# Emission order of the last twelve weight-quantizing slices in a fused attention and FFN kernel

### What is the reference?

```python
x = x + layernorm(attention(layernorm(x)))        # not touched by the change
# x is now [2, 4096, 2048]; w_gate_up [16384, 2048]; w_proj [2048, 8192]
def ternary_quant(w_fp32, g=64):
    w = bf16(w_fp32); w_g = w.reshape(-1, g)
    scale = clip(mean(abs(w_g), -1), 1e-8)
    q = clip(round(w_g / scale), -1, 1)
    return (q * scale).reshape(w.shape)
def ffn(x):
    gate, up = split(einsum('bsd,hd->bsh', x, ternary_quant(w_gate_up)), 2)
    h = silu(gate) * up
    return einsum('bsh,dh->bsd', rms_norm(h), ternary_quant(w_proj))
x = x + layernorm(ffn(layernorm(x)))
```

### What does the change do?

The emission of a quantizing job is cut into the same three steps as for the first 84 slices: A (load, reduce, Abs, Sign, scales), B1 (compare, product, GpSimd multiply) and B2 (transposes, copy). They take a list of jobs and of sets. For slices 84 to 95 a function `rstep` emits the next step that is due of the next unit, one unit at a time, and it is called six times in each block of the second half: once behind the matmuls, twice behind the add, and three times behind the scaled copies. The jobs, sets and instructions are the same ones.

```diff
+        def emit_qA_g(jobs, sets):
...
         def pump_to(upto):
-            while qnext[0] < min(upto, NSLICE):
-                sid = qnext[0]
-                if sid >= RLIM:
-                    pump_half_b()
-                    jobs = qjobs[sid * 4:(sid + 1) * 4]
-                    emit_quant_wave(jobs[0:2], [2, 3], sid)
-                    emit_quant_wave(jobs[2:4], [2, 3], sid)
-                    qnext[0] += 1
-                else:
-                    pump_half_a()
-                    pump_half_b()
+            while qnext[0] < min(upto, RLIM):
+                pump_half_a()
+                pump_half_b()
+
+        RSETS = [2, 3]
+        rst = {"a": 0, "b1": 0, "b2": 0}
+
+        def runit_jobs(u):
+            sid = RLIM + u // 2
+            o = sid * 4 + (u % 2) * 2
+            return qjobs[o:o + 2], sid
+
+        def rstep():
+            if rst["b2"] < rst["b1"]:
+                jobs, sid = runit_jobs(rst["b2"])
+                emit_qB2_g(jobs, RSETS, sid)
+                rst["b2"] += 1
+            elif rst["b1"] < rst["a"]:
+                jobs, sid = runit_jobs(rst["b1"])
+                emit_qB1_g(jobs, RSETS)
+                rst["b1"] += 1
+            elif rst["a"] < (NSLICE - RLIM) * 2:
+                jobs, sid = runit_jobs(rst["a"])
+                emit_qdma_g(jobs, RSETS)
+                emit_qA_g(jobs, RSETS)
+                rst["a"] += 1
...
             for dc in range(DC):
...
                 pump_half_b1()
+                if hhalf == 1:
+                    rstep()
...
+                    rstep()
+                    rstep()
                     for t in range(TT):
...
+                if hhalf == 1:
+                    rstep()
+                    rstep()
+                    rstep()
                 pump_half_b()
                 pump_to(hhalf * (NSLICE // 2) + 32 + dc + 1 + RING)
```

### Where does the old version spend its time?

One profiled execution on the slowest core, in us unless ns is written; L12 is line 12 of the kernel. 1 busy time (PEld: TensorE's weight loads), 2 busy tenths in 40 slices (PEclk: granted clock), 3 DMA queues, 4 the chain that ended last, 5 costly groups with the idle time before them and its releaser, 6 DMA issues.

```text
span 3597.6 us, 39941 instructions; the slowest of 8 cores (3578.0 to 3597.6 us)
## 1 busy us (share of the span) xinstructions
PE 2361.8 (66%) x12872; PEld 1164.5 (32%) x12872; DVE 2077.2 (58%) x2799; ACT 1577.8 (44%) x1925; POOL 1222.0 (34%) x904
## 2 busy tenths in 40 slices
PE   2987666563417888888878888888888744444361
PEld 1433444221113333333334443333333322222130
DVE  4002666215388777777777768777777733333435
ACT  5113555101346666666655555666666522222201
POOL 0221000000045555555545555555555522222210
PEclk9987666786658999999989988999999966666685
DMA  5532000223033333333224333333333221111115
GB/s 157 72 42 21 1 1 1 39 38 96 15 47 48 49 49 49 51 50 48 47 53 82 77 71 48 47 47 48 47 47 47 36 41 29 36 35 30 35 30 187
DMA packets 95086, 179.62 MB, mean 50 GB/s; under 512 B 9760, under 2 KB 34976, under 8 KB 90272
## 3 DMA queue, kind: packets, MB, share of 16 engines
q0 software_dynamic: 81984, 121.67, 22.8%
q1 hardware_dynamic: 5984, 30.21, 2.6%
q10 hardware_dynamic: 6912, 25.17, 1.7%
HBM read 273.48 MB, written 25.17 MB: 83 GB/s over the span
## 4 chain that ended last, share of the span: by engine, by line
PE 41%; issue 13%; ACT 12%; DVE 12%; DMA 11%; POOL 9%; ACTq 0%; DVEq 0%; POOLq 0%; SPq 0%
PE pps L908 14%; PE pjp L996 9%; POOL RD L818 4%; DMA RB<-wgu 4%; ACT RB L840 4%; PE wop L506 3%; PE qps L330 3%; POOL RB L818 2%; POOL RD L716 2%; PE aps L471 2%; PE kvps L361 2%; DMA RB<-wo 2%; PE trc L831 2%; ACT RD L780 1%; PE sps L425 1%
## 5 line engine op out<-in xcount | busy, mean ns | idle before, releaser
L908 PE MATMUL pps<-RC,RB 128*128 128x512 bf16 x4096 | 975.3, 403 | 1.6 <-SPq L85 1.6
L908 PEld LDWEIGHTS pps<-RC,RB 128*128 128x128 bf16 x4096 | 420.0, 103 | 530.5 <-issue 108.0
L996 PE MATMUL pjp<-RA,RB 128*128 128x512 bf16 x2048 | 484.6, 401 | 1.4 <-DVE ssq_h L953 1.4
L818 POOL TENSOR_TENSOR RB<-RB 128x1024 bf16<-128x1024 bf16 x168 | 466.9, 2795 | 18.4 <-DVE RB L812 17.1
L840 ACT ACTIVATE RB<-trc 128x1024 bf16<-128x1024 bf16 x272 | 278.4, 1023 | 211.2 <-PE trc L831 192.2
L818 POOL TENSOR_TENSOR RD<-RD 128x1024 bf16<-128x1024 bf16 x168 | 355.8, 2135 | 0.0
L766 POOL DMA_DIRECT2D RB<-wgu x128 | 71.6, 560 | 786.1 <-ACT RB L785 535.6
L996 PEld LDWEIGHTS pjp<-RA,RB 128*128 128x128 bf16 x2048 | 209.5, 103 | 264.1 <-issue 51.2
L804 DVE TENSOR_TENSOR RB<-RB,qthr 128x1024 bf16<-128x1024 bf16 x168 | 198.3, 1222 | 150.9 <-ACT RB L780 150.6
L716 POOL TENSOR_TENSOR RD<-RD 128x1024 bf16<-128x1024 bf16 x48 | 120.8, 2532 | 427.8 <-DVE RD L710 427.8
L725 PE MATMUL trd<-idn_sb,RD 128*128 128x128 bf16 x384 | 48.5, 306 | 321.5 <-POOL RD L716 321.5
(11 more groups left out here) (152 smaller groups left out, 3499.8 us busy)
## 6 DMA issues: line engine op xcount, KB each, us to landing
RB<-wgu POOLq DMA_DIRECT2D x128, 256.0 KB, 5.7
RD<-wgu POOLq DMA_DIRECT2D x128, 256.0 KB, 6.6
RD<-wp POOLq DMA_DIRECT2D x88, 256.0 KB, 4.9
RB<-wp POOLq DMA_DIRECT2D x40, 256.0 KB, 4.9
RA<-x SPq DMA_DIRECT2D x8, 1024.0 KB, 12.3
RF<-wq POOLq DMA_DIRECT2D x64, 128.0 KB, 3.5
RB<-wo POOLq DMA_DIRECT2D x4, 2048.0 KB, 17.5
x2buf<-RA ACTq DMA_DIRECT2D x8, 1024.0 KB, 3.9
```

Of the source, the lines that this page charges most:

```text
L818: p.op("gpsimd", lambda eng, a=sc["qa"], m=sc["qms"], g=sc["qsg"]: eng.tensor_tensor(out=a, in0=m, in1=g, op=ALU.mult), reads=[("qms", k_) ...
L908: p.op("tensor", lambda eng, ps=ps, c=c, m=m, hcl=hcl, wv=wv: eng.matmul(ps[:, m * 512:(m + 1) * 512], lhsT=wv[:, c, hcl * 128:(hcl + 1) * ...
L996: p.op("tensor", lambda eng, ps=ps, ci=ci, m=m, rb=rb: eng.matmul(ps[:, m * 512:(m + 1) * 512], lhsT=wsl[rb][:, ci * 128:(ci + 1) * 128], ...
```

### How long did it take before?

| | us |
|---|---|
| time, median of 2 runs (3634.92 to 3660.21) | 3647.56 |
| the profiled execution's own time | 3599.22 |
| its span, core 5, the slowest | 3597.6 |
| TensorE busy in the span | 2361.8 (66%) |
| VectorE busy | 2077.2 (58%) |
| ScalarE busy | 1577.8 (44%) |
| GpSimd busy | 1222.0 (34%) |
| 3100 to 3200 us: TensorE / VectorE / ScalarE / GpSimd busy | 40.2 / 37.6 / 24.2 / 28.5 |

### What did the forecast say?

The prediction took a chain through VectorE, GpSimd and the load as the bound: 5.9 us less per block, 0.7 to 1.4 given back, about 4.5 net, 54 us in 12 blocks; from 3647.6 to 3594 us, range 3555 to 3635.

### Did it help?

Run time went down by 1.8%.

| | before | after |
|---|---|---|
| median, us | 3614.08 (10 runs, 3591.23 to 3663.93) | 3589.10 (11 runs, 3525.51 to 3612.20) |
| profiled execution's own time, us | 3599.22 | 3531.88 |
| median first-to-last add over the 8 cores, us | 622.4 | 559.6 |

The ratio of the times after and before is 0.9824, with a 95% interval of 0.9758 to 0.9889; 1.76% of some 3592 us is 63 us. The two medians differ by only 25.0 us, because both also hold executions in which cores ran at a lower clock than the others, which the ratio leaves out. The kernel is faster; whether by more or by less than 2%, the interval doesn't tell.

What follows compares the result with a forecast made beforehand.

Steps and rivals of the forecast that it cites:

- The bound: Second half's output projection on core 5: a chain through VectorE, GpSimd and the load, 47.9 us per block, not an engine.
- The first move: First quantizing unit of each block: its reduces and scales run under the matmuls; with the copies moved too, 5.9 us less.
- The second move: Output's transposes and scaled copies, 3.0 us, go behind the first unit's transposes, under the second unit's load of 3.8 us.
- what is given back: Second unit's reduce in each block waits for the scaled copies, which gives back 0.7 to 1.4 us.
- strongest counter-case: Each block's matmuls: longer or split gaps hold the clock at half, +98 us, 3746 us; slower had chance 0.04.

### Why was the prediction right in direction and mechanism, and wrong in the size?

The main cause of the measured outcome: the last part of the kernel, from the first to the last add of its 16 output blocks, is a serial chain, and in the twelve blocks with quantizing that chain lost 71.4 us outside the matmuls, 5.95 per block, by two moves that add up; the blocks' matmuls grew by 8.6 us, because they ran longer at half clock. The net of 62.9 us, 622.5 to 559.6 from the first to the last add, is the whole gain of about 63.

**The bound.** The forecast took the stretch for a serial chain through VectorE, GpSimd and the load, with every engine mostly idle. That held: the busy times of VectorE, ScalarE and GpSimd are unchanged to within 0.3%, and only the order of emission changed.

**The first move.** It said that the reduces and scales of the first unit (3.0 us) would leave the chain and run under the matmuls. With this move alone the stretch outside the matmuls was 36.7 us shorter, 3.06 per block. With both moves GpSimd starts 4.8 us after the add's start, where it took 10.8; the forecast had 4.9 from the last matmul.

**The second move.** It said that the output's transposes and copies (3.0 us) would go under the second load. With this move alone the stretch outside the matmuls was 35.5 us shorter, 2.96 per block.

**The step that failed: what is given back.** The forecast charged 0.7 to 1.4 us per block for the copies that delay the second reduce, put 1.4 into its sum without a reason for the upper end, and so came to 4.5 net and 54 us in all. The delay is real but small. On core 5 the copies ended 4.3 us after GpSimd's multiplies in nearly all twelve blocks, where the forecast had 4.5; the load had landed after 3.7 to 3.95 in eleven of them, as forecast; the second unit's reduces began at 4.2. Of that delay little reaches the chain. GpSimd's two starts are 15.80 us apart before and 15.89 after, means of the twelve blocks, so 0.1 us per block was given back. With seven of the eight copies left out after the change the mean is 15.70, which prices the copies at 0.2.

**What it left out of the sum: the clock.** Its strongest counter-case was a clock held at half through all the matmuls, which would have made the kernel 98 us slower in all; the sum itself had nothing for the clock and kept the 15.2 us per block that the trace of before showed. The matmuls did run longer at half clock, but that took only 8.6 us more in all, some 0.7 per block of the twelve. By the Trainium skill, page "TensorE: Matmul & The Clock Gate", section "What's actually happening", the array runs at half clock by default and activity releases it; the trace agrees, with a granted clock of 0.50 at the start of the blocks looked at and 0.99 to 1.00 in their later part.

Per block on core 5, in means of the twelve:

| us | before | after |
|---|---|---|
| from the add to GpSimd's first start | 10.83 | 4.78 |
| from there to its second start | 15.80 | 15.89 |
| from there, over the matmuls, to the next add | 21.26 | 21.97 |

The block lost 6.05 us in the first row, for the 5.9 forecast, and gave back 0.1 in the second and 0.7 in the third. The two errors, 1.4 charged for some 0.1 and nothing charged for the 0.7 of the clock, went opposite ways, so that 5.2 per block stand against the 4.5 forecast. That they nearly offset each other is luck.

**The time.** The forecast subtracted 54 us from 3647.6, the median of two executions. The profiled execution of before had taken 3599.2, and the one after took 3531.9, so the start of the sum was some 50 us too high. That the forecast of 3594 us lies near the measured median, 3589.1, is luck too: the medians of before and after, 3614.1 and 3589.1, differ by 25.0 us, less than half of the 54 forecast. The ratio of 0.9824, a change of 1.8% or 63 us, is the better measure of what the change does, and the forecast change was 1.5%.

### What carries over to other kernels?

Where an engine runs its instructions in the order of emission, one whose input is already there is best emitted ahead of the one that waits for the slow producer: here a wait of some 20 us for the matmuls stood in front of 3.0 us of reduces, and moving them ahead was worth 3.06 us per block. Work that must be done but feeds nothing near belongs behind the issue of the next load; what it then costs is read from which wait ends last, not from its own length. Where TensorE idles between bursts, count a saving on the chain apart from the burst: the same 64 matmuls took 14.9 to 16.5 us in blocks with quantizing, and leaving the copies out of the kernel before, a cut of 21.3 us outside them, brought only 13.5.

### What did the runs show of the hardware?

A shorter gap in front of the matmuls did not give a shorter half-clock phase. On the cores shown, the 15 blocks' matmuls took 224.0 us before; 228.4 with the early reduces alone, 228.3 with the moved copies alone and 229.2 after the change without the copies; and 232.5 after the change and 231.7 before it without the copies. The order has no relation to how much was saved outside them. Between neighbouring blocks of one execution the half clock reached 2.4 or 4.8 us into the matmuls after the change, and 4.9 or 1.9 in the kernel before without the copies.

This is mostly not scatter: while the quantizing lasts it repeats with the blocks. After the change the adds of core 5 stand 42.1 and 43.2 us apart in turn, each to 0.2. In the kernel before without the copies (core 1) the distances go round in three from the third on, 46.0, 46.8 and 47.3 us, and with the moved copies alone (core 1) in four, 45.3, 44.8, 44.6 and 46.2. Before the change they stay at 47.7 to 48.0 from the third on. That the matmuls' length comes from when the clock rises is shown by the stretches; what sets the pattern was not tried.
